# Seven resident blocks of normalised rows, read one at a time in the even heads 2 to 14 and not together ahead of head 0

**Trace summary.** How to read it: one execution, slowest core, us unless ns; L and a number is a source line. 1 busy time by engine, 2 the same in 40 slices (tenths; PEclk the granted TensorE clock), 3 DMA queues, 4 the chain that set the end, 5 groups by cost and what they waited for, 6 DMA issues and landing times.

```text
span 2126.6 us, 40458 instructions; the slowest of 8 cores (2119.5 to 2126.6 us)
## 1 busy us (share of the span) xinstructions
PE 2069.8 (97%) x14842; PEld 1201.8 (57%) x15070; DVE 1046.0 (49%) x2214; ACT 690.4 (32%) x1065; POOL 91.5 (4%) x148
## 2 busy tenths in 40 slices
PE   4999999999999999999999999999999999999999
PEld 3787444666666666666666654444444444444444
DVE  5674000566666666666666654333444433344433
ACT  4575101455555555555555530000000000000000
POOL 1000000000000000000000010000000000000000
PEclk9999999999999999999999999999999999999999
DMA  9858942688988888998988899999898899889974
GB/s 253 243 199 182 186 74 46 130 128 137 137 138 137 137 137 137 136 137 136 137 136 129 139 257 221 207 189 188 197 191 192 195 198 194 189 189 188 197 175 107
DMA packets 586047, 352.37 MB, mean 166 GB/s; under 512 B 482688, under 2 KB 518144, under 8 KB 580224
## 3 DMA queue, kind: packets, MB, share of 16 engines
q1 hardware_dynamic: 521008, 227.59, 53.6%
q0 software_dynamic: 46272, 88.61, 25.8%
q10 hardware_dynamic: 18576, 33.56, 4.8%
HBM read 284.09 MB, written 25.17 MB: 145 GB/s over the span
## 4 chain that ended last, share of the span: by engine, by line
PE 94%; DMA 4%; issue 1%; DVE 0%; ACT 0%; SPq 0%; POOL 0%; ACTq 0%; DVEq 0%; POOLq 0%
PE ps_all L1387 21%; PE ps_all L1358 18%; PE ps_all L757 8%; PE ps_all L814 7%; PE ps_all L877 6%; PE ps_all L893 6%; PE ps_all L834 5%; PE ps_all L876 5%; PE ps_all L823 5%; PE ps_all L846 4%; PE ps_ka L693 2%; PE ps_kb L695 2%; PE ps_all L942 2%; DMA PT<-P 1%; DMA wkv_bf<-wkv_t 1%
## 5 line engine op out<-in xcount | busy, mean ns | idle before, releaser
L1358 PE MATMUL ps_all<-oT,wo_r 128*128 128x512 bf16 x1788 | 400.8, 379 | 1.9
L1089 DVE TENSOR_REDUCE negm<-ps_all 128x1 f32<-128x2048 f32 (+7 forms) x256 | 347.7, 1358 | 85.2 <-PE ps_all L877 70.8
L1162 ACT ACTIVATE P<-ps_all,negm 128x2048 bf16<-128x2048 f32 (+7 forms) x256 | 312.2, 1221 | 188.7 <-DVE negm L1089 183.7
L1358 PEld LDWEIGHTS ps_all<-oT,wo_r 128*128 128x128 bf16 x1824 | 178.5, 98 | 215.2 <-issue 0.2
L1431 ACT ACTIVATE g_t<-ps_all,bias 128x512 f32<-128x512 f32 x64 | 44.0, 687 | 780.8 <-PE ps_all L1387 741.5
L1473 DVE TENSOR_TENSOR g_t<-ps_all,g_t 128x512 f32<-128x512 f32 x63 | 43.6, 692 | 493.4 <-ACT g_t L1431 493.4
L1463 DVE TENSOR_SCALAR w_nat<-q_st,scz 128x128 bf16<-128x128 int32 x1024 | 268.4, 349 | 17.9 <-PE ps_x L929 14.8
L877 PE MATMUL ps_all<-krT,qr 128*128 128x512 bf16 (+1 forms) x640 | 224.4, 359 | 3.3
L876 PE MATMUL ps_all<-kn,qn 128*128 128x512 bf16 (+1 forms) x576 | 205.2, 356 | 1.3 <-ACT P L1162 1.3
L1086 DVE TENSOR_TENSOR ps_all<-ps_all,mask_sb 128x256 f32<-128x256 f32 x256 | 110.1, 430 | 165.3 <-PE ps_all L877 158.8
L814 PE MATMUL ps_all<-c_qT,wh 128*128 128x512 bf16 x736 | 174.4, 379 | 1.7
(11 more groups left out here) (102 smaller groups left out, 2125.6 us busy)
## 6 DMA issues: line engine op xcount, KB each, us to landing
q_st<-q_t SPq DMA_DIRECT2D x62, 1024.0 KB, 6.9
xa<-x_ln SPq DMA_DIRECT2D x32, 1024.0 KB, 8.1
wo_r<-wout_t POOLq DMA_DIRECT2D x64, 512.0 KB, 7.1
wh<-wh_t POOLq DMA_DIRECT2D x32, 640.0 KB, 8.7
x_t<-x_res ACTq DMA_DIRECT2D x64, 256.0 KB, 4.5
out_own<-x_t ACTq DMA_DIRECT2D x63, 256.0 KB, 3.8
wqd_bf<-wqd_t POOLq DMA_DIRECT2D x12, 1024.0 KB, 11.1
xn_scr<-xnT_own SPq DMA_DIRECT2D x1, 8192.0 KB, 53.7
```

Source lines behind the costliest of these rows:

```text
L1089: ve.tensor_reduce(negm[h % 2][:, p:p + 1], ps_all[:, 512 * fb:512 * fb + 256 * (i + 1)], axis=AX.X, op=ALU.max, negate=True).then_inc(s_m ...
L1162: ac.activation(P[p % 4][:, 0:256 * (i + 1)], ps_all[:, 512 * fb:512 * fb + 256 * (i + 1)], AF.Exp, bias=negm[h % 2][:, p:p + 1], accum_ou ...
L1358: mm = pe.matmul(bank(P_BANKS[u % 6]), wo_r[k][:, (K % 16) * 128:(K % 16) * 128 + 128], oT[:, K * NT + hf * 512:K * NT + hf * 512 + 512], ...
```

**Starting point.**

| | before |
|---|---|
| time, median of 3 runs | 2126.85 us |
| the runs | 2125.43, 2126.85, 2348.19 us |
| profiled execution: its time | 2128.21 us |
| profiled execution: its span | 2126.6 us |
| spans of the 8 cores | 2119.5 to 2126.6 us |
| TensorE (PE) busy | 2069.8 us, 97% of the span |
| VectorE (DVE) busy | 1046.0 us, 49% |
| ScalarE (ACT) busy | 690.4 us, 32% |
| GpSimd (POOL) busy | 91.5 us, 4% |
| chain that ended last | PE 94%, DMA 4%, issue 1% |

**Computes.**

```python
xn = _layernorm(x, axis=-1)
s = _L0_attn_ref(xn, ...)          # c_q, c_kv, rotary parts, causal softmax, w_out
# in _L0_ffn_ref: w = qweight * scales + scaled_zeros; out = xn @ w.T + bias
g = _silu(_L0_ffn_ref(xn, ...))
x = x + s * g
```

**Patch.** The one load of seven blocks, 1792 KB, that GpSimd issued ahead of head 0 is taken out. In its place one block of 256 KB is loaded in each turn h = 2, 4, ..., 14 of the loop over heads, behind the load of the weights of head h + 2. Each of the seven adds 16 to the same semaphore, so TensorE waits for 7 x 16 = 112 ahead of block 25.

```diff
             load_pair(2)
-            gp.wait_ge(xs_st, 16)
-            gp.dma_start(out=xnT_e[:].rearrange("p (k n) -> p k n", k=7),
-                         in_=xn_scr.rearrange("(k p) n -> p k n", p=128)[:, 25:32, :]).then_inc(xr_ld[5], 16)
             for h in range(H - 2):
                 load_head(h + 2)
                 if h % 2 == 1 and h <= 25:
                     load_pair((h + 5) // 2)
+                if h % 2 == 0 and 2 <= h <= 14:
+                    k = h // 2 - 1
+                    if k == 0:
+                        gp.wait_ge(xs_st, 16)
+                    gp.dma_start(out=xnT_e[:, k * NT:k * NT + NT],
+                                 in_=xn_scr[(25 + k) * 128:(26 + k) * 128, :]).then_inc(xr_ld[5], 16)
...
                     if u == 0 and K in (0, 8, 12, 16, 21, 25):
-                        pe.wait_ge(xr_ld[(0, 8, 12, 16, 21, 25).index(K)], 16)
+                        pe.wait_ge(xr_ld[(0, 8, 12, 16, 21, 25).index(K)], 16 if K < 25 else 112)
```

**Forecast.** The prediction took TensorE to bound the attention stage, with transfers counting only where a transpose of probabilities lands late. It summed 2126.1 - 1 (big load gone) + 0.25 (seven loads) to about 2125.3 us, range 2120 to 2130 us.

**Outcome.** Change in run time: +0.25%.

| | before | after |
|---|---|---|
| time, median of 11 runs | 2127.09 us | 2132.74 us |
| profiled execution: time, span | 2128.21, 2126.6 us | 2130.81, 2129.2 us |
| spans of the 8 cores in it | 2119.5 to 2126.6 us | 2122.1 to 2129.2 us |
| PE busy in its slowest core | 2069.8 us | 2083.9 us |

The ratio is 1.0025 with a 95% interval of 1.0016 to 1.0034: slower by 0.25%, or 0.0025 x 2127 = 5.3 us. It is clear of noise and lies above the predicted range of 2120 to 2130 us. One of the 11 runs after (2458.3 us) and three of those before (2164.57 us and more) were disturbed and are left out of the ratio.

A forecast was written before the change was run, and what follows sets the result against it.

The forecast's parts named there:

- Bound by TensorE in the heads, transfers count only where a transpose lands late: Attention stage: TensorE, busy 25.79 of 26 us, sets the pace; transfers count only where a transpose of probabilities lands late.
- The seven loads in heads 2 to 14 cost 0 to 0.5 us: Heads 2 to 14: loads of 256 KB, 1.7 us each behind an even head's weights, together cost 0 to 0.5 us.
- Taking the big load away gains 0 to 2.5 us, 1 us in the middle: Start of the heads: TensorE's 2.51 us idle behind the first transpose might shrink, gaining 0 to 2.5 us, middle 1 us.
- The 12.12 us transpose of head 1 should stay: Transpose issued at 422.60 us: no part of the big load runs beside it, so its 12.12 us should stay.
- The strongest other way, each small load delays a transpose by 1.7 us, 2138 us: Heads 2 to 14: TensorE waits each load's whole 1.7 us, 12 us in all, 2138 us; within 2% (that band 0.97).
- The range, 2120 to 2130 us: Whole kernel: the time was to lie between 2120 and 2130 us 8 times in 10, around 2125.3 us.

**Why the prediction was wrong.**

The prediction was 2125.3 us, about 1 us less than before, with a range of 2120 to 2130 us; the median after was 2132.74 us, a ratio of 1.0025 to the kernel before.

The main cause of the measured outcome: without the load of 1792 KB ahead of head 0, the first transpose of probabilities and the 640 KB of weights of head 2, which are issued within 0.5 us of each other at the start of the heads, share the DMA engines for longer until both have landed. The transpose took 9.5 to 10.9 us before and 11.0 to 15.3 us after, TensorE waited 1.7 to 3.2 us for it before and 3.2 to 7.6 us after, and its clock was down behind the longer waits. With the big load put back and the seven small ones kept, the transpose was back at 9.3 to 10.7 us and the time at 1.0001 of the kernel before (0.999 to 1.0011). With the weights held back in the kernel after until the first transpose had landed, six of eight cores had no wait for a transpose in head 0; the time was 1.0013 (1.0003 to 1.0024) all the same, as the weights then met later transposes.

- **Bound by TensorE in the heads, transfers count only where a transpose lands late.** Right. A head in the middle, from one issue of a head's weights to the next, took 26.69 us before and after, and the loss stands in one late transpose.
- **The seven loads in heads 2 to 14 cost 0 to 0.5 us.** Right: nothing. Heads with a block and heads without took the same 26.69 us. The size of 1.7 us for one was no time to landing (9.7 us), but none was waited for.
- **Taking the big load away gains 0 to 2.5 us, 1 us in the middle.** This is the step that failed, and in its sign. I had read that the load landed at 388.2 us, just as the transpose was issued, and that the transpose shared its 10.20 us with the weights that stay. Both were right. From this I bounded the effect at zero on one side: a transfer that is gone can't delay anything. But it had made the meeting of the other two short. In place of a gain of 1 us stood a loss of 5.3 us, 0.0025 of 2127 us. On core 5 after, the first head (from the first issue of weights to the second) took 35.42 us, where it took 28.62 us on core 6 before: 4.4 us more of wait (6.9 against 2.5), and 2.4 us at the lower clock, as the first 28 matmuls behind the wait show (6.23 us against 3.80 us).
- **The 12.12 us transpose of head 1 should stay.** Wrong. A wait in head 1 stood on two of eight cores before and on none after, where that head took 27.0 us on all eight and the next one 26.4 us. With the big load put back it stood on one core of eight. So it came on single cores, the profiled one among them, and not on all; that core lost 4.2 us by it before, which is why the two profiled spans differ by only 2.6 us.
- **The strongest other way, each small load delays a transpose by 1.7 us, 2138 us.** It had the right side by luck, with the wrong mechanism; nothing of it was found.
- **The range, 2120 to 2130 us.** Its upper end had no term for the slowest core. Before, the wait was long on one core or another; after, it was long on all four odd cores of the profile, at 7 us or so, and in each of the ten runs after that the ratio uses an odd core ended last. In these ten the even cores took 2123.5 us in the mean and the odd ones 2129.2 us; 26 runs of the kernel before, on another chip, have 2124.3 and 2125.1 us, and the kernel with one block ahead of head 0, on that same chip and as slow as the kernel after, has 2124.6 and 2131.8 us. So nearly all of the loss is that of the odd cores. A time that is the highest of eight rises with how often a core is hit, and not only with the mean.

What stays open is why the big load shortens the meeting. One block of 256 KB didn't, however near to the transpose it ran; five blocks in one load brought about half of it back (1.0010, odd cores 12.4 to 13.9 us); so neither the place in the queue nor idle engines explain it alone. The same 1792 KB on ScalarE's queue left the transpose at 14.5 to 15.3 us on three of the odd cores, which points at GpSimd's own queue, but that run had another wait of 1.0 to 3.2 us in front and a rest of 3.9 to 6.2 us behind the load, and isn't clean. One thing goes with it in the traces: when the weights' first packet came, 1450 to 1560 packets of the transposes had moved on the odd cores after, and 1780 to 1910 on the even ones (1810 to 1880 on all eight before). Whether the earlier meeting is a cause isn't shown.

**What to carry to other kernels.**

A transfer that nobody waits for may still set how two others meet, so taking it away has no safe side: where the chain shows a transfer of 10 us that takes 4.6 us in the median of the run, as the transposes did here, look at what shares the engines with it, and give the term both signs. Before moving loads out of a full stretch, put the moved part in and leave the old one standing, in one experiment: it separates what the new place costs from what the old place gave. With eight cores, read the same wait on all of them: the core of the page before had a wait in head 1 that only one other core had.

**What the runs showed of the hardware.**

- Single packets of the weights of head 2 (128 of 5120 bytes) took 0.4 us in the median in both kernels. The longest took 1.2 to 2.1 us by core beside the first transpose before, and 2.0 to 6.1 us after (5.2 to 6.1 us on the odd cores). The longest packet of 256 bytes of a transpose beside them took 1.8 us before and 2.0 us after, so the slowest of the weights' packets make the difference: a tenth of them took over 3.0 us on core 5 after, and over 1.1 us on core 6 before.
- Odd and even cores differed under the same program: 14.6 to 15.3 us against 11.0 to 13.0 us for the first transpose after; before, it was 10.1 to 10.9 us against 9.5 to 10.6 us. The Trainium skill, "DMA: Bandwidth & Descriptors", section "iDMA fabric — 4 AXI ports for 8 engines, asymmetric across TPBs", says that the even and the odd core of a pair share an HBM stack; no run here tells whether that makes the difference.
- About a microsecond of distance went with a large difference: in the run with the big load on ScalarE's queue, the three cores that issued the weights 0.7 to 1.5 us behind the first transpose had no wait for it, and the five that issued them 0.45 us behind it waited 2.7 to 7.5 us. That the distance is the reason isn't shown, as the work ahead differed by core too.
